# Column numbers for one-hot comparisons in PSUM, rank scan in PSUM, paired weight sums, written-out last stage

### Which function is being tuned?

```python
# layer 0
h = (x - mean) * rsqrt(var + eps) * gamma + beta                  # over the nodes
feat_in, feat_out = h @ W_in + b_in, h @ W_out + b_out
a_in = segment_sum(feat_in[src] * edge_weight[:, None], dst)
a_out = segment_sum(feat_out[dst] * edge_weight_n2[:, None], src)
xi, hh = concatenate((a_in, a_out), 1) @ W_x2i + b_x2i, h @ W_h2h
gate, new = sigmoid(xi_i + hh_i), tanh(xi_n + hh_n)
x = layernorm(x + new + gate * (h - new))
# layer 1
f = (x - mean) / (std + 1e-4)
x = layernorm(x + segment_sum(edge_weight[:, None] * f[src], dst) @ weight + bias)
```

### What does the change do?

- `iota`, the column numbers 0 to 127, is copied into PSUM before each stretch, and the one-hots of the gathers, of the weight sums and of the summing of messages compare with that copy.
- The scan of the rank steps writes over its input in PSUM instead of into SBUF, and the instructions after it read it there.
- The weight sums of two groups are made together at every odd group, in two halves of one PSUM bank, and are added later.
- The last stage is written out for its 49 tiles: TensorE reads its operand in place without ScalarE's copy and uses eight PSUM banks; the deviation is taken for 4 tiles at once; ScalarE normalises in place of VectorE; four tiles are stored by one DMA.
- A count that was in the last PSUM bank moves to another.

```diff
-        result = area(3072, [4, D])
+        result = area(0, [2 * RING, D])
...
+        numbers_in, numbers_out = banks67[:, NM:NM + P], ps[5][:, 0:P]
...
+            def last_deviation(b):
+                act.wait_ge(S["e_mv"], NT + batch(b)[-1] + 1)
+                act.sem_inc(S["may"], 1)
+                ts = slice(batch(b)[0], batch(b)[-1] + 1)
+                nc.scalar.activation(rstd_all[:, ts], mv_all[:, ts, 1], ACT.Sqrt, bias=eps_c[:, :]).then_inc(S["l_dev"], 1)
+
+            def last_normalise(b):
+                act.wait_ge(S["l_rstd"], b + 1)
+                need(act, S[f"result_stored{b % 2}"], b // 2 * 16)
+                act.sem_inc(S["may"], 1)
+                for t in batch(b):
+                    last = nc.scalar.activation(result[:, t % (2 * RING), :], node_c[:, t, 0:D], ACT.Identity,
+                                                bias=neg_mean[:, t:t + 1], scale=rstd_all[:, t:t + 1])
+                last.then_inc(S["result"], 1)
+            for b in range(BATCHES):
+                last_deviation(b)
+                last_normalise(b)
...
-                    pe.wait_ge(S["w_hot"], g + 1)
-                    pe.wait_ge(S["out_carried"], g + 1)
-                    need(pe, S["w_added"], g - 1)
-                    for j in range(CPG):
-                        last = nc.tensor.matmul(ps[4 + h][0:1, 0:P], big[:, s, j, D + 1:D + 2], hot_w[:, h, j, :], start=j == 0, stop=j == CPG - 1)
-                    last.then_inc(S["w_mm"], 1)
+                    if s % 2:
+                        pe.wait_ge(S["w_hot"], g + 1)
+                        pe.wait_ge(S["out_carried"], g + 1)
+                        need(pe, S["w_added"], g - 1)
+                        for k in range(2):
+                            for j in range(CPG):
+                                last = nc.tensor.matmul(ps[4][0:1, k * P:(k + 1) * P], big[:, s - 1 + k, j, D + 1:D + 2], hot_w[:, k, j, :],
+                                                        start=j == 0, stop=j == CPG - 1)
+                            last.then_inc(S["w_mm"], 1)
...
-            over_tiles(pe, second_step)
+            pe.wait_ge(S["second_done"], 1)
+            for t in range(NT):
+                if t >= 8:
+                    pe.wait_ge(S["e_y"], NT + t - 7)
+                for k in range(2):
+                    last = nc.tensor.matmul(ps[t % 8][:, 0:D], node_a[:, t, k * P:(k + 1) * P], w1[:, k, :], start=k == 0, stop=k == 1)
+                last.then_inc(S["e_mm"], 1)
...
+            V.tensor_copy(numbers_in, iota[:, :])
...
-            def hot_in(g, s):
+            def hot_in(g, s, numbers):
 
                 need(dve, S["in_mm"], g - 1)
-                V.tensor_tensor(hot[:, s % 2, :, :], iota[:, :].rearrange("p (o n) -> p o n", o=1).broadcast_to([P, CPG, P]),
+                V.tensor_tensor(hot[:, s % 2, :, :], numbers[:, :].rearrange("p (o n) -> p o n", o=1).broadcast_to([P, CPG, P]),
...
-                    V.tensor_scalar(cnt[:, bass.ds(k, 1)], scan[:, NM - 1:NM], rest_cnt[:, bass.ds(k, 1)], None, ALU.add)
-                    return V.scalar_tensor_tensor(picked, half_win_m, iota_w[:, bass.ds(k, 1)], scan_m, ALU.is_equal, ALU.mult)
+                    V.tensor_scalar(cnt[:, bass.ds(k, 1)], picked[:, NM - 1:NM], rest_cnt[:, bass.ds(k, 1)], None, ALU.add).then_inc(S["rank_chain"], 1)
+                    dve.wait_ge(S["rank_chain"], k * 5 + 4)
+                    return V.scalar_tensor_tensor(picked, half_win_m, iota_w[:, bass.ds(k, 1)], picked, ALU.is_equal, ALU.mult)
                 return [step(0, lambda: V.scalar_tensor_tensor(picked, half_win_m, iota_w[:, bass.ds(k, 1)], unit,
                                                                ALU.is_equal, ALU.mult)),
-                        step(1, lambda: V.tensor_tensor_scan(scan_m, picked, zeros[:, 0, 0:1].broadcast_to([P, NM]), 0.0, ALU.add, ALU.max)),
+                        step(1, lambda: V.tensor_tensor_scan(picked, picked, zeros[:, 0, 0:1].broadcast_to([P, NM]), 0.0, ALU.add, ALU.max)),
                         step(2, pick),
-                        step(3, lambda: V.tensor_tensor(rank_m, rank_m, picked, ALU.add))]
+                        step(4, lambda: V.tensor_tensor(rank_m, rank_m, picked, ALU.add))]
...
-            def add_weights(g, h, low):
-
-                dve.wait_ge(S["w_mm"], g + 1)
-                need(dve, S["w_added"], g)
-                o = in_w_row[:, bass.ds(low, P)]
-                V.tensor_tensor(o, o, ps[4 + h][0:1, 0:P], ALU.add).then_inc(S["w_added"], 1)
-
-            def out_hots(i, s):
+            def add_weights(i, s):
+
+                g = RING * i + s
+                lows = two_lows(i, s)
+                dve.wait_ge(S["w_mm"], g + 2)
+                for k in range(2):
+                    need(dve, S["w_added"], g + k)
+                    o = in_w_row[:, bass.ds(lows[k], P)]
+                    V.tensor_tensor(o, o, ps[4][0:1, k * P:(k + 1) * P], ALU.add).then_inc(S["w_added"], 1)
+
+            def out_hots(i, s, numbers=numbers_out):
...
-                V.tensor_tensor(hot_w[:, h, :, :], iota[:, :].rearrange("p (o n) -> p o n", o=1).broadcast_to([P, CPG, P]),
+                V.tensor_tensor(hot_w[:, h, :, :], numbers.rearrange("p (o n) -> p o n", o=1).broadcast_to([P, CPG, P]),
...
-                    if s % 2:
-                        lows = two_lows(i, s - 1)
-                        for k in range(2):
-                            add_weights(g - 1 + k, 1 - h + k, lows[k])
+                    if s == 2:
+                        add_weights(i, 0)
+                    elif s == 0 and not first:
+                        add_weights(i - 1, 2)
...
+            iota_ps = ps[7][:, 0:P]
+            link(V.tensor_copy(iota_ps, iota[:, :]))
...
-                V.tensor_tensor(hot_b[k], iota[:, :].rearrange("p (o n) -> p o n", o=1).broadcast_to([P, CPG, P]),
+                V.tensor_tensor(hot_b[k], iota_ps[:, :].rearrange("p (o n) -> p o n", o=1).broadcast_to([P, CPG, P]),
...
+            def last_scale(b):
+                ts = slice(batch(b)[0], batch(b)[-1] + 1)
+                dve.wait_ge(S["l_dev"], b + 1)
+                dve.sem_inc(S["may"], 1)
+                link(V.reciprocal(rstd_all[:, ts], rstd_all[:, ts]))
+                V.scalar_tensor_tensor(neg_mean[:, ts], mv_all[:, ts, 0], -1.0, rstd_all[:, ts], ALU.mult, ALU.mult).then_inc(S["l_rstd"], 1)
+
+            for t in range(NT + 5):
+                if t < NT:
+                    dve.wait_ge(S["e_mm"], NT + t + 1)
+                    V.tensor_tensor(node_c[:, t, 0:D], node_c[:, t, 0:D], ps[t % 8][:, 0:D], ALU.add).then_inc(S["e_y"], 1)
+                if 0 <= t - 1 < NT:
+                    dve.wait_ge(S["e_y"], NT + t)
+                    dve.wait_ge(S["e_mv"], NT + t - 2)
+                    V.bn_stats(bn6[:, (t - 1) % 2, :], node_c[:, t - 1, 0:D]).then_inc(S["e_bn"], 1)
+                if 0 <= t - 2 < NT:
                     dve.wait_ge(S["e_bn"], NT + t - 1)
-                    need(dve, S["result"], t - 5)
                     dve.sem_inc(S["may"], 1)
-                    V.bn_aggr(mv[:, two, :], bn6[:, two % 2, :]).then_inc(S["e_mv"], 1)
-
-            for t in range(8):
-                second_step(t, t % 4)
-            with dve.Fori(2, FULL // 4) as i:
-                now[0] = i
-                for s in range(4):
-                    second_step(4 * i + s, s)
-            for t in range(FULL, FULL + 5):
-                second_step(t, t % 4)
+                    V.bn_aggr(mv_all[:, t - 2, :], bn6[:, (t - 2) % 2, :]).then_inc(S["e_mv"], 1)
+                if t >= 7 and t % RING == 3 and t < NT + 3:
+                    last_scale(t // RING - 1)
+                if t == NT + 4:
+                    last_scale(BATCHES - 1)
```

More of the change, by code:

```diff
@@ L232, in gnn_program @@
         in_w = sb("in_w", [P, NT])
+        neg_mean = in_w
         const_b = area(0, [2, 2 * D])
@@ L276, in gnn_program, with batch @@
         PREP = RANKED
+        BATCHES = -(-NT // RING)
+        def batch(b):
+            return range(b * RING, min((b + 1) * RING, NT))
         block = ctx.enter_context(nc.Block())
@@ L438, in _ @@
             sp.sem_inc(S["x1_ready"], 1)
-            def result_store(t, s):
-                sp.wait_ge(S["result"], t + 1)
-                if isinstance(t, int) and t == FULL:
-                    for lo, hi in ((0, TAIL // 16 * 16), (TAIL // 16 * 16, TAIL)):
[L445 to L451, removed]
+            for b in range(BATCHES):
+                t, r = b * RING, b % 2 * RING
+                sp.wait_ge(S["result"], b + 1)
+                if b < BATCHES - 1:
+                    sp.dma_start(out[t * P:(t + RING) * P, :].rearrange("(t p) d -> p t d", p=P),
+                                 result[:, r:r + RING, :]).then_inc(S[f"result_stored{b % 2}"], 16)
+                else:
+                    for lo, hi in ((0, TAIL // 16 * 16), (TAIL // 16 * 16, TAIL)):
```

(55 more changed lines are left out.)

### What does the profiler show before the change?

One profiled execution on the slowest core, in us unless ns is written; L12 is line 12 of the kernel. 1 busy time (PEld: TensorE's weight loads), 2 busy tenths in 40 slices (PEclk: granted clock), 3 DMA queues, 4 the chain that ended last, 5 costly groups with the idle time before them and its releaser, 6 DMA issues.

```text
span 3685.8 us, 65065 instructions
## 1 busy us (share of the span) xinstructions
PE 2706.4 (73%) x13420; PEld 2077.6 (56%) x13420; DVE 2214.1 (60%) x5356; ACT 1029.5 (28%) x3123; POOL 2703.4 (73%) x2755
## 2 busy tenths in 40 slices
PE   4666767777777777769999999976666665555557
PEld 3454555445454554458888886434545555555554
DVE  7876864444343344337777776985556666666657
ACT  2343333333333233325555555540000000000003
POOL 6777767777777777767777775876777777777771
PEclk8888879988888898879999999997887777787778
DMA  5446636666666666659999996443333333333332
GB/s 157 140 142 186 192 110 215 203 204 203 205 203 207 200 205 208 191 167 295 294 293 292 293 294 202 143 136 112 105 104 104 105 106 104 105 105 105 105 105 86
DMA packets 317812, 638.40 MB, mean 173 GB/s; under 512 B 57346, under 2 KB 135599, under 8 KB 317676
## 3 DMA queue, kind: packets, MB, share of 16 engines
q0 software_dynamic: 122112, 335.31, 28.7%
q1 hardware_dynamic: 192956, 298.18, 27.0%
q10 hardware_dynamic: 2608, 3.40, 0.3%
HBM read 479.98 MB, written 156.69 MB: 173 GB/s over the span
## 4 chain that ended last, share of the span: by engine, by line
POOL 34%; PE 26%; issue 20%; DMA 9%; DVE 7%; ACT 2%; SPq 1%; DVEq 1%; ACTq 0%; POOLq 0%
POOL columns L557 10%; PE ps L1021 10%; POOL messages L514 10%; POOL work L557 9%; PE ps L852 7%; POOL work L495 5%; PE ps L967 3%; PE ps L1086 3%; DMA messages<-work,stage 2%; DMA work<-in_x,stage 2%; DMA work<-place_row 2%; DMA columns<-x_table,wh 1%; DVE work L1777 1%; DVE work L1776 1%; PE ps L981 1%
## 5 line engine op out<-in xcount | busy, mean ns | idle before, releaser
L495 POOL DMA_INDIRECT work<-in_x,stage x832 | 853.1, 1025 | 284.1 <-issue 231.4
L514 POOL DMA_INDIRECT messages<-work,stage x832 | 826.7, 994 | 269.4 <-issue 239.6
L852 PE MATMUL ps<-work 128*128 128x128 f32 x3328 | 482.7, 306 | 197.1 <-ACT work L603 176.7
L1923 DVE TENSOR_TENSOR node_a<-node_a,ps 128x256 f32 x880 | 370.3, 421 | 417.4 <-PE ps L1086 215.8
L852 PEld LDWEIGHTS ps<-work 128*128 128x128 f32 x3328 | 456.0, 218 | 267.8 <-ACT work L603 224.8
L967 PE MATMUL ps<-work 128*128 128x256 f32 x1664 | 487.4, 444 | 156.2 <-DVE work L1602 155.3
L557 POOL DMA_INDIRECT columns<-x_table,wh x480 | 458.6, 955 | 146.2 <-issue 140.7
L664 ACT ACTIVATE work<-ps,columns 128x256 f32<-128x256 f32 x832 | 325.9, 474 | 723.9 <-PE ps L967 598.9
L1086 PE MATMUL ps<-work,columns 128*128 128x128 f32 x1920 | 341.9, 351 | 238.5 <-DMA columns<-x_table,wh 238.4
L967 PEld LDWEIGHTS ps<-work 128*128 128x128 f32 x1664 | 354.9, 222 | 264.2 <-issue 157.6
L557 POOL DMA_INDIRECT work<-x_table,wh x400 | 381.5, 954 | 132.9 <-issue 117.9
(11 more groups left out here) (267 smaller groups left out, 3464.6 us busy)
## 6 DMA issues: line engine op xcount, KB each, us to landing
work<-messages SPq DMA_DIRECT2D x232, 520.0 KB
work<-place_row SPq DMA_DIRECT2D x208, 256.0 KB
work<-in_x SPq DMA_DIRECT2D x256, 128.0 KB
gate_rows<-work SPq DMA_DIRECT2D x49, 384.0 KB
columns<-gate_rows SPq DMA_DIRECT2D x49, 384.0 KB, 3.0
work<-in_x,stage POOLq DMA_INDIRECT x832
messages<-work,stage POOLq DMA_INDIRECT x832, 2.7
messages<-zeros SPq DMA_DIRECT2D x50, 260.0 KB
```

Of the source, the lines that this page charges most:

```text
L495: nc.gpsimd.indirect_dma_start(out=big[:, s, j, 0:D], out_offset=None, in_=table, in_offset=bass.IndirectOffsetOnAxis(ap=stage[:, s, j:j + ...
L514: nc.gpsimd.indirect_dma_start(out=messages, out_offset=bass.IndirectOffsetOnAxis(ap=stage[:, s, j:j + 1], axis=0), in_=big[:, s, j, :], i ...
L852: last = nc.tensor.matmul(ps[4 + h][:, k * P:(k + 1) * P], big[:, s, j, k * P:(k + 1) * P], hot[:, h, j, :], start=j == 0, stop=j == CPG - 1)
L1923: last = V.tensor_tensor(tile_of(node_a, w), tile_of(node_a, w), ps[2 * (g % LAST_SUMS) + k // 2][:, (k % 2) * D:(k % 2 + 1) * D], ALU.add)
```

### How fast was the old version?

| stretch, us | what runs | PE busy | DVE busy | ACT busy | POOL busy | granted clock | DMA share |
|---|---|---|---|---|---|---|---|
| 300 to 600 | first gather and its end | 203.77 | 209.85 | 105.71 | 217.42 | 0.82 | 0.57 |
| 1200 to 1500 | scatter | 231.58 | 120.05 | 95.51 | 228.84 | 0.88 | 0.64 |
| 1850 to 2200 | gather and sums of messages | 344.18 | 250.86 | 190.23 | 264.67 | 1.00 | 0.91 |
| 3000 to 3400 | second layer | 232.12 | 249.82 | 0.00 | 303.37 | 0.76 | 0.37 |
| 3600 to 3686 | last stage | 61.24 | 66.19 | 33.28 | 4.53 | 0.88 | 0.26 |

### Did it help?

Faster: a run takes 1.6% less time than it did.

The changed kernel took 3625.91 us (median of 4 runs, 3617.06 to 3628.91) against 3684.49 us of the kernel before: a ratio of 0.9836, 95% interval 0.9815 to 0.9858. It is about 59 us faster. The forecast was 3637 us.

A forecast was written before the change was run, and what follows sets the result against it. GpSimd's back-to-back indirect DMAs were taken to bound the first gather and scatter, TensorE the combined stretch. Gains of 15 (first gather), 22 (scatter), 2 (combined stretch) and 10 us (last stage) sum to 49 us: 3637 us, range 3606 to 3668.

The forecast's parts named there:

- First gather: First gather stretch: 368 GpSimd issues with about 70 ns of excess are 26 us; shifts of x stay, 15 us gained.
- Scatter: Scatter stretch: 832 GpSimd issues with about 37 ns of excess are 31 us; 22 us gained.
- Pairing of the weight sums: Scatter stretch: it only reorders TensorE, which has slack there, and gives nothing by itself.
- Combined stretch: Combined stretch: 464 issues pay 70 ns too, but TensorE, busy 344 of 350 us, sets the pace; 2 us gained.
- Second layer: Second layer's gathers: GpSimd's instructions are already at 955 ns, so it doesn't change.
- Last stage: Last stage: VectorE loses two of five instructions a tile, TensorE needs 1.1 us each; 12 less 2 for drain, 10 us gained.
- loss of clock: Combined stretch: at clock 0.85 instead of 1.00 its 590 us grow by 100, kernel about 3740 us; chance of slower 0.04.

### Why was the prediction right, and where its terms were off?

The main cause of the 59 us is the one that was forecast. GpSimd issues indirect DMAs almost without a rest in the first gather and the scatter, and one that starts while a VectorE instruction with two SBUF operands is open waits until that is over. With the column numbers put back into SBUF alone the kernel's ratio to the one before rose from 0.9836 to 0.9911, 28 of 60 us; with the scan alone put back it was 0.9868, 12 us; each is good to about 10 us. The new last stage alone gives 0.9934, 24 us by the ratio and 19.8 us in the trace, the second cause. The waiting is visible. From 60 to 480 us of the kernel before, all 41 GpSimd instructions that started under a one-hot comparison with two SBUF operands were lengthened, to 1.30 us in the mean; with the column numbers in PSUM none of 28 was (0.95 us). VectorE's product of 1.09 us beside a GpSimd instruction made that 1.27 and 1.66 us long when both operands were in SBUF, ending 0.82 us after the product each time, and left it at 0.94 us when one was in PSUM.

This agrees with the Trainium skill's "SBUF — State Buffer", section "Who interferes with whom": a VectorE instruction with two SBUF inputs contends with a GpSimd instruction that reads SBUF, and the shared ports are an exclusive lock. A distance of 0.82 us, however long the VectorE instruction is, fits such a lock. The same section tells of a probe in which a `tensor_tensor` did not stall DMAs, with a reason marked as inferred; here a `tensor_tensor` comparison did, with 1.46 us beside it and 0.95 us without it, and the measurement decides.

Term by term:

- First gather, forecast 15 us of an excess of 26, measured 22.2. The step that missed is the share: 11 us of excess were left to the shifts of x, which keep two SBUF operands. From 60 to 480 us of the kernel before, 26.5 us of excess are 17.4 after the one-hots, 6.9 after the product that reads the scan and 2.0 after the shifts. (Excess is counted above 0.95 us, and put down to the VectorE instruction that ended 0.82 us before the GpSimd one.) In the changed kernel 2.5 us are left, nearly all after the shifts, and the mean is 956 ns. The product met GpSimd only 10 times; at 1.09 us it costs 0.7 us each time, the one-hot of 0.69 us 0.4 us.
- Scatter, forecast 22 us, measured 13.6, and the hand-over behind it took 6.3 of that back. This term failed. The step was that most of the excess over 955 ns was the weight sums' one-hot and would go with it. The mean fell by 14 ns only, 12 us over 832 instructions. The other one-hot there, a comparison with one tensor input from SBUF, was untouched, and I had read the second layer's 955 ns as proof that such instructions are harmless. They aren't: from 700 to 1500 us, 2.1 of 16.4 us of GpSimd's excess ended with it before the change, and 6.3 of 8.9 us after it.
- Pairing of the weight sums, forecast nothing. That nearly holds in sum: 2.6 us less in the scatter by two runs with SBUF numbers, some 5 us more at the hand-over (13.2 us in the mean of three kernels with sums group by group, 17.9 us in that of four with paired sums), since TensorE, which turns the sums into columns for 18 to 21 us, starts that later against the end of the scatter. The forecast saw neither part. It frees a PSUM bank, in which the column numbers of this stretch lie.
- Combined stretch, forecast 2 us, measured 8.9. (The forecast took its length as 590 us; it was 623.3.) TensorE does set the pace, at 98.3% busy before, and the remaining 1.7% of some 620 us, 10 us, was passed over; its busy share rose to 99.4%. Not all of this is the numbers': four kernels with SBUF numbers took 617.8 to 623.3 us here (620.1 in the mean), three with PSUM numbers 614.4, 614.4 and 616.4, so about 5 of the 8.9 us belong to the numbers, and the rest is within what traces of the same code differ by.
- Second layer, forecast unchanged: 1107.0 and 1107.5 us.
- Last stage, forecast 10 us, measured 19.5. The term of TensorE's time was mis-sized: I divided its busy 54.3 us by 49 tiles and took 1.1 us as a floor. That was the time of a TensorE that waits between its matmuls, at a granted clock of 0.91 in mid-stage; fed without a break, at 0.96, it is busy 44.2 us, and how the difference divides between the two wasn't tried. What bounds the new stage is VectorE with three instructions of a tile, which start over again every 0.86 us (1.34 us before). Its end, one batch after another, costs about 5 us from VectorE's last statistics to the last store.
- The loss of clock that was named as the way to a slower kernel didn't come: the granted clock of the combined stretch is 1.00 before and after, and in the scatter it rose from 0.88 to 0.92.

The errors partly cancelled: scatter and hand-over fell 15 us short, while first gather, combined stretch and last stage brought 24 us more. That the sum came within 11 us of the measured time is partly luck.

### What carries over to other kernels?

Where GpSimd's indirect DMAs follow each other with only the fixed gap, read their mean against their median. A mean well above it says that something meets them; look in the timeline for the VectorE instruction that is open at their start, and move one of its two SBUF operands into PSUM, the ones with the most excess behind them first. Count again afterwards: another instruction may meet GpSimd more often than before. An engine's busy time isn't its floor when it was being starved: take the floor from a stretch where it runs without waits. And count a wait of one or two per cent on the bounding engine of a long stage: here 1.7% of 620 us was 10 us.

### What did the runs show of the hardware that was not expected?

- A GpSimd indirect DMA that starts under a VectorE instruction with two SBUF operands ends 0.81 to 0.82 us after it, in the four such cases worked out above. Alone it takes 0.94 to 0.95 us (0.96 in the scatter). So it meets VectorE in about its first 0.13 us. In the first gather of the kernel before, 47 two-operand comparisons began 0.03 us or more after a GpSimd instruction; 35 left it at its length, and in the 12 other cases another VectorE instruction was already open at its start.
- The cost therefore depends on phase. In the first gather, taking away the 1.09 us and 0.69 us instructions took 76 ns off the mean; in the scatter, with the same 0.69 us one-hot, putting its numbers into PSUM took only 6 to 10 ns off (990 to 984 and 980 ns in two kernels).
- A comparison with one tensor input of 512 columns, all in SBUF, meets GpSimd too. When it is open at the start, the GpSimd instruction ends 0.82 us after it (1.19 us instead of 0.96); when it begins some 0.5 us after GpSimd's instruction, it is itself the one held up (0.69 us instead of 0.49). The form with one operand in SBUF and one in PSUM, 672 to 693 ns, shows neither.
- A memset of 1.79 us over a whole GpSimd indirect DMA left that at 0.96 us; with the one-input comparison directly behind the memset, such a DMA took 3.44 us. Why is open.
